# Two more expert halves beside a recurrent scan, an early first weight load, and broadcast rows copied to SBUF

**Trace summary.** One profiled execution on the slowest core, in us unless ns is written; L12 is line 12 of the kernel. 1 busy time (PEld: TensorE's weight loads), 2 busy tenths in 40 slices (PEclk: granted clock), 3 DMA queues, 4 the chain that ended last, 5 costly groups with the idle time before them and its releaser, 6 DMA issues.

```text
span 8611.9 us, 83022 instructions; the slowest of 8 cores (8590.2 to 8611.9 us)
## 1 busy us (share of the span) xinstructions
PE 5906.5 (69%) x24033; PEld 2392.3 (28%) x24427; DVE 2787.9 (32%) x4295; ACT 1547.6 (18%) x3342; POOL 334.0 (4%) x516
## 2 busy tenths in 40 slices
PE   2247777755889888988888888835456555655545
PEld 1112222213344333434344333311112111211111
DVE  0011101032222222222222222245554555455555
ACT  2323333320101010101001010112112211221111
POOL 0000000000000000000000000000000000000000
PEclk6556556566999999999999999965556555555677
DMA  1033323202111222221222222210000000000012
GB/s 45 0 52 55 62 47 53 45 31 39 33 27 25 35 40 40 40 40 27 47 45 40 40 40 45 34 13 3 10 10 6 5 10 10 6 5 5 1 19 50
DMA packets 149683, 254.59 MB, mean 30 GB/s; under 512 B 64470, under 2 KB 65046, under 8 KB 147222
## 3 DMA queue, kind: packets, MB, share of 16 engines
q0 software_dynamic: 139008, 217.22, 16.1%
q1 hardware_dynamic: 10262, 32.04, 1.2%
HBM read 449.50 MB, written 8.39 MB: 53 GB/s over the span
## 4 chain that ended last, share of the span: by engine, by line
PE 55%; DVE 16%; DMA 14%; issue 8%; ACT 6%; DVEq 1%; another core or an unknown queue 0%; ACTq 0%; POOLq 0%; SPq 0%; PEldq 0%
PE psA L1029 47%; DMA w1b<-w 9%; PE psB L1029 7%; DVE mcols L1029 4%; ACT tanh_bf L1029 3%; DMA w1f<-w 2%; DMA w2c<-w 2%; ACT PT L1029 2%; DVE xA L1029 2%; DVE Qpair L1029 1%; DVE qraw L1029 1%; DVE mtmp L1029 1%; DVE rowT L1029 1%; DVE mcol L1029 1%; ACT rowT L1029 1%
## 5 line engine op out<-in xcount | busy, mean ns | idle before, releaser
L1029 PE MATMUL psA<-xS,w1b 128*128 128x512 bf16 x7511 | 1863.7, 398 | 313.3 <-DMA w1b<-w 300.6
L1029 PE MATMUL psA<-hbuf,w2c 128*128 128x512 bf16 x8026 | 1791.0, 382 | 81.6 <-DVE hbuf L1029 67.6
L1029 DVE TENSOR_SCALAR hbuf<-psA,b1c 128x512 bf16<-128x512 f32 x512 | 384.5, 751 | 2529.8 <-PE psA L1029 2444.4
L1029 PEld LDWEIGHTS psA<-xS,w1b 128*128 128x128 bf16 x7680 | 758.4, 99 | 1226.2 <-issue 410.2
L1029 PEld LDWEIGHTS psA<-hbuf,w2c 128*128 128x128 bf16 x8192 | 797.0, 98 | 1057.5 <-issue 124.5
L1029 PE MATMUL psB<-tanh_bf,AT_s 128*128 128x1 bf16 x2047 | 335.2, 164 | 624.4 <-ACT tanh_bf L1029 527.9
L1029 ACT ACTIVATE tanh_bf<-psB,c_n 128x1 bf16<-128x1 f32 x2047 | 539.0, 263 | 1015.8 <-PE psB L1029 1015.8
L1029 ACT ACTIVATE hbuf<-psA,b1c 128x512 bf16<-128x512 f32 x512 | 351.7, 687 | 1427.0 <-PE psA L1029 1395.7
L1029 PEld LDWEIGHTS psB<-tanh_bf,AT_s 128*128 128x128 bf16 x2047 | 212.1, 104 | 1101.1 <-issue 1093.4
L1029 ACT ACTIVATE PT<-psA 128x512 bf16<-128x512 f32 (+3 forms) x448 | 308.3, 688 | 1027.2 <-PE psA L1029 1015.9
L1029 DVE SCALAR_TENSOR_TENSOR ytmp<-psA,b2c,g_sb 128x512 f32<-128x512 f32 x256 | 192.2, 751 | 575.1 <-PE psA L1029 563.3
(11 more groups left out here) (155 smaller groups left out, 3804.3 us busy)
## 6 DMA issues: line engine op xcount, KB each, us to landing
w2c<-w POOLq DMA_DIRECT2D x192, 512.0 KB, 5.1
w1b<-w POOLq DMA_DIRECT2D x160, 512.0 KB, 5.3
w1f<-w POOLq DMA_DIRECT2D x64, 256.0 KB, 4.1
xA<-xT SPq DMA_DIRECT2D x8, 1024.0 KB, 16.9
out<-ost SPq DMA_DIRECT2D x8, 1024.0 KB, 10.1
xA<-xT SPq DMA_DIRECT2D x8, 768.0 KB, 13.5
Qh<-Qpair SPq DMA_DIRECT2D x16, 256.0 KB, 3.7
Kh<-Qpair SPq DMA_DIRECT2D x16, 256.0 KB, 3.5
```

The costliest lines, as they stand in the source:

```text
L1029: ins = getattr(eng_obj, method)(*args, **kw)
```

**Timings so far.**

| | before |
|---|---|
| median of 3 runs | 8628.63 us (8608.39 to 9153.63) |
| the profiled execution: its time, its span | 8613.57 us, 8611.9 us |
| busy, of the span | PE 69%, DVE 32%, ACT 18%, PEld 28%, POOL 4% |
| chain that ended last | PE 55%, DVE 16%, DMA 14%, issue 8%, ACT 6% |
| DMA `w1b<-w`, its share of that chain | 9% |
| PE idle before `psA<-xS,w1b`, ended by DMA `w1b<-w` | 300.6 us |
| DVE TENSOR_TENSOR 128x512 f32, both operands in SBUF (`xB<-xB,ytmp`) | 693 ns each |
| the same, one operand in PSUM (`ost<-ost,psB`, last layer norm) | 687 ns each |

**Computes.**

```python
def step(state, inp):                       # T = 2048 steps, one after the other
    u_t, sp_t = inp
    state = jnp.tanh(state @ A.T + u_t @ B.T) + sp_t
    return state, state @ C.T
x = layernorm(x + scan_mixer(x))            # D = 1024, state 128
# mixture of experts, computed densely: E = 8, H = 4096
h = relu(einsum('nd,edh->neh', x, w1) + b1)
y = einsum('neh,eho->neo', h, w2) + b2
x = layernorm(x + einsum('ne,neo->no', dense_gate, y))
x = layernorm(x + causal_attention(x))      # 16 heads
x = layernorm(x + rwkv_channel_mix(x))
```

**Change tried.**

`KA` goes from 8 to 10. The first half's first-layer weights are loaded into `w1f`, issued before the lone scan; in the stage with the scan `w1f` and `w1b` swap their turns. In every layer norm ScalarE copies the two broadcast rows from PSUM to SBUF, and VectorE reads the copies. The load helpers are moved up unchanged.

```diff
-    KA = 8
+    KA = 10
     mark("P2_scan")
+    if stage >= 4:
+        w1f_load(HALVES[0][0], HALVES[0][1])
+    w1f_pre = V("w1l")
     for t in range(0, TS):
         scan_step(t)
...
+        rsc = ((ytmp, g_sb), (gscr[:, 0:TS], gscr[:, TS:2 * TS]))
         for nt in nts:
...
+            rA, rB = rsc[nt % 2]
+            E("scalar", "activation", rA, bank(q), AF.Copy,
+              w=(("bcl", V("bcl")), ("apl", max(0, V("apl") - 1))), s="bcs")
+            E("scalar", "activation", rB, bank(q + 1), AF.Copy, s="bcs")
             for c in range(NCH):
                 E("vector", "tensor_tensor", dst[:, c, lo:lo + TS],
-                  src_t[:, c, lo:lo + TS], bank(q), ALU.mult,
-                  w=((("bcl", V("bcl")),) if c == 0 else ()))
+                  src_t[:, c, lo:lo + TS], rA, ALU.mult,
+                  w=((("bcs", V("bcs")),) if c == 0 else ()))
                 E("vector", "tensor_tensor", dst[:, c, lo:lo + TS],
-                  dst[:, c, lo:lo + TS], bank(q + 1), ALU.subtract)
+                  dst[:, c, lo:lo + TS], rB, ALU.subtract)
...
-    def moe(nts, halves, pp, hook=None):
+    def moe(nts, halves, pp, hook=None, pre=None):
...
-        w1_load(halves[0][0], halves[0][1], w=zw)
-        w1done[0] = V("w1l")
+        if pre is None:
+            w1_load(halves[0][0], halves[0][1], w=zw)
+            w1done[0] = V("w1l")
+        else:
+            w1done[0] = pre
...
-                if (hi + 1) % 2 == 0:
+                if (hi + 1) % 2 == (0 if pre is None else 1):
                     w1_load(e2, h2, w=wn)
                 else:
                     w1f_load(e2, h2, w=wn)
...
-                frag = pp and hi % 2 == 1
+                frag = pp and hi % 2 == (1 if pre is None else 0)
...
-                moe(CH_NTS[0], HALVES[:KA], pp=True, hook=hook)
+                moe(CH_NTS[0], HALVES[:KA], pp=True, hook=hook, pre=w1f_pre)
```

More of the change, by code:

```diff
@@ L297, in build, with w1_load, w1f_load, w2_load @@
     barrier()
+    def w1_load(e, half, w=()):
+        for dk in range(NCH):
+            E("gpsimd", "dma_start", out=w1b[:, dk, :],
+              in_=w1_d[e, dk * 128:(dk + 1) * 128, half * 2048:(half + 1) * 2048],
+              w=(w if dk == 0 else ()), s="w1l", n=16)
+    def w1f_load(e, half, w=()):
+        for dk in range(NCH):
+            for j in range(2):
+                c0 = half * 2048 + j * 1024
+                E("gpsimd", "dma_start", out=w1f[dk][j],
+                  in_=w1_d[e, dk * 128:(dk + 1) * 128, c0:c0 + 1024],
+                  w=(w if (dk == 0 and j == 0) else ()), s="w1l", n=16)
+    def w2_load(e, half, w=(), wo=None):
+        done = []
+        for o in range(NCH):
+            wait = w if o == 0 else ()
+            if wo is not None:
+                wait = wait + (("mm2", wo[o]),)
+            E("gpsimd", "dma_start", out=w2c[:, o],
+              in_=w2_d[e, half, o].rearrange("j p h o -> p j h o"),
+              w=wait, s="w2a", n=16)
+            done.append(V("w2a"))
+        return done
+    HALVES = [(e, h) for e in range(NE) for h in range(2)]
     ssb = (psB[:, 0:1], psB[:, TS:TS + 1])
```

**Effect.** Faster: a run takes 1.3% less time than it did.

| | before | changed |
|---|---|---|
| median | 8667.46 us (8608.39 to 9208.33, 10 runs) | 8794.65 us (8514.51 to 9061.10, 9 runs) |
| executions with no slower die | 8608.39 to 8674.49 us (6) | 8514.51 to 8532.97 us (4) |
| the execution whose trace is read here | 8613.57 us | 8920.61 us, its cores 4 to 7: 8505.8 to 8514.4 us |
| mean span of the cores read | 8600.2 us (8 cores) | 8510.7 us (4 cores) |
| ratio, executions with no slower die | | 0.9871, 95% interval 0.9828 to 0.9914 |

The change makes the kernel faster by 1.3% (0.9% to 1.7%).

What follows compares the result with a forecast made beforehand. In the enlarged stage the state scan, at 0.67 us a step, was taken as the limit, not the matrix work. The terms 60 - 46 - 117 + 8 = -95 us gave 8534 us, 8 in 10 between 8495 and 8585.

Steps and rivals of the forecast that it cites:

- a longer scan stage: Stage with the state scan: two more expert halves, steps staying 1536, charged only 2 x 30 = +60 us.
- no first weight load to wait for: Before the first expert matmul: the preload removes a 47 us window with TensorE nearly still, -46 us.
- shorter later expert stages: Expert stages after the scan: two fewer (half, 512-token tile) pairs at 58.4 us each, -117 us.
- longer layer norms: Five layer norms: two 0.6 us copies exposed once per norm, plus slower reads, +8 us.
- a misread ratio: Scan stage: about one step per first-layer matmul after the change, in place of 1.26 before.
- The rival: Scan stage: a half, held by its own matmul chain, keeps 158.6 us; +163 us, 8792 us in all; given little chance.
- 30 us for each half: Scan stage: time beyond the steps, 240 us over 8 halves, put down to second-layer matmuls, where few steps run.

**Why the prediction was right.**

The prediction forecast 8534 us, from 8495 to 8585, as the sum of four terms: a longer scan stage (+60 us), no first weight load to wait for (-46), shorter later expert stages (-117), and longer layer norms (+8). The time came out 1.3% shorter than before (ratio 0.9871), the cores' mean span -89.5 us against the forecast -95. All four terms came out, with a misread ratio in the first one's reasoning that did no harm here.

**The main cause.** The gain comes from expert work moved under the scan of the hidden state, whose steps cost 0.67 us with or without a matmul between them. With the number of expert halves beside the scan raised from 8 to 10 alone (early load and norms left as they were), the mean span went from 8600.2 to 8542.0 us: the later expert stages became 117.7 us shorter and the scan stage 54.5 us longer. The early weight load removed a wait of 44 us besides, and the norms took 8 of them back.

**The scan stage: +60 forecast, +61.1 measured.** The prediction said that the 1536 steps at 0.67 us set the stage and that a half adds only about 30 us, its second-layer matmuls. A half took 158.6 us with 8 halves and 133.2 us with 10; without its steps (192 and 153.6 of 0.67 us) that leaves 30.0 and 30.3 us. The rival, that a half keeps its 158.6 us whatever the number of steps, is refuted by the same two numbers. That a matmul in a step costs nothing is borne out too: in the kernel before, one core's stage has 448 steps with no matmul between, 0.683 us on average, and 1016 with one first-layer matmul, 0.688 us. The 30 us are not all second-layer work: with 8 halves a second layer lasts 34.3 us and holds 11 steps, so 27 us are its own, and the other 3 us are what the steps beside the first layer take beyond 0.67 us each.

**The limit of that step.** "30 us for each half" is not a constant of the kernel. The prediction gave 1.26 steps to each first-layer matmul before and about one after. Those are the steps to each hook, a place in the code where steps may be put in (152 to a half: after each of 128 first-layer matmuls, 16 hidden chunks and 8 output chunks). To each first-layer matmul it was 1.5 steps before and 1.2 after. The size of the term held because at 10 halves there is still one step to a hook, so that no step has two first-layer matmuls ahead of it. With 12 halves (0.84 steps to a hook) 204 steps on one core had two and took 0.85 us on average in place of 0.67. A half then kept 34.3 us (120.1 - 128 x 0.67), and the mean span was 8510.6 us, the same as with 10. The term of 30 us a half would have promised another 60 us there. The 204 steps account for some 37 us of the difference between a stage by that term (1389 us) and the measured 1441.5 us (an estimate, 204 x 0.18); most of the rest is in the steps with one matmul, 0.714 us on average against 0.698 with 10 halves.

**The early load: -46 forecast, about -43.5 measured.** The first expert matmul came 42.0 us earlier, although the longer norm in this stretch cost 1.5 us. The prediction took a whole window of 47 us, less a little; the wait in it was 44.07 us. That loads do not slow the scan that runs alone is borne out: its last tanh ended at 425.9 us with the early load and at 425.9 us without, in the mean of the cores.

**The later stages: -117 forecast, -118.4 measured.** There were two (half, tile) pairs less, at 58.4 us each. The weight reloads that TensorE has to wait for stayed 16, as forecast: it waited 298.3 us for them before and 291.4 us after.

**The norms: +8 forecast, +8.4 measured.** Reading SBUF saved nothing per operation (692 against 687 ns), and the copies were exposed once a norm. The five norms became 1.50, 1.65, 1.77, 1.78 and 1.75 us longer, the first with one tile of 512 tokens, the second with three and the others with four: nearly all of it is paid once, whatever the number of tiles. The Trainium skill, page VectorE: DVE Perf Modes, section on the TRN2 errata, lists a fixed cost of 120 cycles for a VectorE operation from PSUM and 58 from SBUF, by which the copies would have saved some 65 ns an operation (an estimate, 62 cycles at 0.96 GHz); the same section also gives (N + 151) / 0.96 ns for an fp32 tensor_tensor, 691 ns at 512. The measurement decides for the second: 692 ns from SBUF, and no more from PSUM.

**What stays open.** With the early load and the copies the scan stage was 4.1 us longer at 8 halves (1271.8 against 1267.7) and 6.6 us longer at 10 (1328.8 against 1322.2), where the spread over cores in one kernel is up to 3.8 us. At 10 halves TensorE's waits for the gate row on core 4 went from 9.6 to 15.1 us; at 8 they stayed at 5.1, so they are not the whole of it, and no run separates the reason. With the number of halves left at 8 the other two edits brought 23.5 us and not the 35 that the load and the norms alone would give; besides the scan stage, 5.1 us lie in the attention, which no edit touched. No run has the early load or the copies alone; their shares are read from the stretches and the norms of the traces.

**What to carry to other kernels.**

A chain of short dependent steps that leaves an engine idle in each step can take dense work into those waits for nothing: here one 128x512 matmul to each step of 0.67 us, and not two. Before moving more in, count the steps against the places where they are put, and look at the order that comes out: at 0.84 steps to a place, some steps had two matmuls and others none, and the gain of moving two more halves was already zero. The trade is the dense work's price where it was (58 us for a half over one tile) against the part of it that can't hide in the chain (30 us a half). Before copying an operand to a nearer memory, compare two rows of the same shape that differ only in where they read: here 687 ns from PSUM and 693 ns from SBUF said in advance that there was nothing to win.

**What the runs showed of the hardware that was not expected.**

The gain from filling the scan's waits ends sharply: from 8 to 10 halves the trade was -118.4 + 61.1 us, from 10 to 12 it was -110.1 + 112.7 us. TensorE still waited for a tanh 126.1 us in the stage with 12 halves, against 113.1 us with 10: the waits did not vanish. On one core 132 steps had no first-layer matmul ahead of them, while 204 had two and took 0.85 us in place of 0.67. So idle time left on an engine, taken as a sum over a stage, doesn't say that more work fits into it in the order the program has. Whether another order, with one matmul to each step, would bring the gain on at 12 halves is not shown.
